# Moving one small reciprocal on VectorE: where the softmax sums are inverted in a latent attention

## The edit

In each step from 2 on VectorE takes the reciprocal ahead of the split of `ptr`, where it stood behind it. In steps 0 and 1, which have no `ptr`, it stands right behind the maximum, where it stood at the end of the step. No operation is added or dropped, and the other engines' lists are the same.

```diff
                         dve.wait_ge(*full(x))
                         dve.tensor_reduce(mxs[:, u:u + 2], psum(x)[:, :].rearrange("p (i k) -> p i k", i=2),
                                           AX_X, ALU.max, negate=True).then_inc(max_made, 1)
+                        if n < 2:
+                            dve.wait_ge(*emptied(x))
+                            dve.reciprocal(mxs[:, u + 4:u + 6], mxs[:, u + 2:u + 4]).then_inc(recip_made, 1)
                         if n > 0:
...
                     elif x[0] == "ptr":
                         b = x[2]
-                        low(ptw[b % 4][:, 1, :, :].rearrange("p k n -> p (k n)"), x, ptw_high, n - 1,
-                            ptw[b % 4][:, 0, :, :].rearrange("p k n -> p (k n)"))
                         if n < NB * G1:
                             dve.wait_ge(*emptied(("sc", n // NB, n % NB)))
                             dve.reciprocal(mxs[:, u + 4:u + 6], mxs[:, u + 2:u + 4]).then_inc(recip_made, 1)
+                        low(ptw[b % 4][:, 1, :, :].rearrange("p k n -> p (k n)"), x, ptw_high, n - 1,
+                            ptw[b % 4][:, 0, :, :].rearrange("p k n -> p (k n)"))
...
                     elif x[0] != "wo2":
                         fold_low1(x)
-                if n < 2:
-                    dve.wait_ge(*emptied(("sc", 0, n)))
-                    dve.reciprocal(mxs[:, u + 4:u + 6], mxs[:, u + 2:u + 4]).then_inc(recip_made, 1)
```

## What the kernel has to compute

```python
q_hk = (hidden_q @ Wq.T).reshape(b, s, H, K)
q_big = jnp.einsum('bshk,hkq->bshq', q_hk, w_kc_q)
q_r = jnp.einsum('bshq,hqr->bhsr', q_big, W_qr)
k_r = jnp.einsum('bld,hdr->bhlr', kv_rope, W_kr)
scores = jnp.einsum('bhsr,bhlr->bhsl', q_r, k_r)
attn = jax.nn.softmax(scores, axis=-1)
ctx_c = jnp.einsum('bhsl,bld->bhsd', attn, kv_rope)
ctx_lat = jnp.einsum('bhsd,hkd->bshk', ctx_c, w_kc_kv)
out = ctx_lat.reshape(b, s, H * K) @ Wo.T
```

## Where the time went without the edit

| | |
|---|---|
| time, median of 3 runs | 569.3 us (568.92 to 570.93) |
| profiled execution: its own time, its span | 571.33 us, 569.4 us |
| busy share of the span: PE, DVE, ACT, POOL | 95%, 63%, 48%, 27% |
| granted TensorE clock, mean | 0.997 of full |
| chain that ended last, by engine | PE 60%, DVE 27%, ACT 7%, issue 4%, DMA 1%, POOL 0% |
| latent attention, 222 to 385 us: PE busy | 156.31 of 163.00 us |
| the same from 262 to 326 us: PE busy | 64.00 of 64.00 us |
| the 30 reciprocals of L1800 | from 232.4 to 374.5 us, 155 ns each (median) |

### Its profile

How to read it: one execution, slowest core, us unless ns; L and a number is a source line. 1 busy time by engine, 2 the same in 40 slices (tenths; PEclk the granted TensorE clock), 3 DMA queues, 4 the chain that set the end, 5 groups by cost and what they waited for, 6 DMA issues and landing times.

```text
span 569.4 us, 7788 instructions
## 1 busy us (share of the span) xinstructions
PE 540.6 (95%) x2922; PEld 432.5 (76%) x2922; DVE 361.5 (63%) x732; ACT 273.2 (48%) x507; POOL 153.5 (27%) x178
## 2 busy tenths in 40 slices
PE   5999999999799999999999989989999999999997
PEld 2665666867688877789889868779987877777785
DVE  4588379968879995555475379878766343454400
ACT  4975303368757345553363464534245544563200
POOL 5140200220738014211111115300022433596000
PEclk9999899999999999999999999999999999999999
DMA  8440142170060130600420020301005341110001
GB/s 349 193 148 1 45 177 105 44 295 2 0 251 38 32 126 1 249 1 2 157 94 1 1 92 1 139 2 52 1 1 184 135 151 57 57 46 1 2 37 38
DMA packets 7381, 47.09 MB, mean 83 GB/s; under 512 B 816, under 2 KB 1072, under 8 KB 4272
## 3 DMA queue, kind: packets, MB, share of 16 engines
q1 hardware_dynamic: 7344, 46.59, 21.7%
HBM read 45.54 MB, written 1.05 MB: 82 GB/s over the span
## 4 chain that ended last, share of the span: by engine, by line
PE 60%; DVE 27%; ACT 7%; issue 4%; DMA 1%; SPq 0%; POOL 0%; DVEq 0%; ACTq 0%
PE bank L470 12%; PE bank L472 10%; PE bank L471 10%; PE bank L559 3%; PE bank L684 2%; DVE STG L1900 2%; PE bank L809 2%; PE bank L1022 2%; PE bank L1021 2%; PE bank L1020 2%; PE bank L772 2%; PE bank L733 2%; DVE CONST L1583 2%; DMA STG<-in_wq 1%; PE bank L481 1%
## 5 line engine op out<-in xcount | busy, mean ns | idle before, releaser
L2023 POOL TENSOR_SCALAR PW<-PW,CONST 128x256 f32<-128x256 f32 x64 | 30.0, 482 | 119.5 <-DVE CONST L1800 109.5
L1962 POOL TENSOR_TENSOR RING<-STG,RING 128x512 fp32r<-128x512 f32 (+1 forms) x27 | 31.7, 1200 | 78.2 <-DVE NX L1477 39.8
L1900 DVE TENSOR_TENSOR STG<-STG,bank 128x512 f32<-128x512 f32 x33 | 22.5, 682 | 33.1 <-ACT STG L1387 33.0
L1424 DVE TENSOR_TENSOR PTW<-bank,PTW 128x512 fp32r<-128x512 f32 x32 | 22.1, 690 | 32.8 <-ACT PTW L1091 32.8
L470 PE MATMUL bank<-XT,RING 128*128 128x512 f32 (+1 forms) x104 | 38.3, 368 | 2.3 <-DVE STG L1900 1.4
L1319 ACT ACTIVATE PW<-bank,CONST 128x256 f32<-128x256 f32 x32 | 15.2, 475 | 51.4 <-DVE CONST L1787 51.4
L1991 POOL TENSOR_SCALAR STG<-STG,CONST 128x512 f32<-128x512 f32 x24 | 19.6, 839 | 75.1 <-DVE CONST L1591 75.1
L471 PE MATMUL bank<-XT,RING 128*128 128x512 f32 (+1 forms) x104 | 37.2, 357 | 0.0
L472 PE MATMUL bank<-XT,RING 128*128 128x512 f32 (+1 forms) x104 | 37.1, 357 | 0.0
L684 PE MATMUL bank<-FCT,XT 128*128 128x512 f32 x128 | 31.5, 397 | 0.7 <-ACT HB L1225 0.5
L712 PE MATMUL bank<-PJT,HT 128*128 128x512 f32 x128 | 30.4, 394 | 0.3 <-issue 0.3
(11 more groups left out here) (311 smaller groups left out, 1601.3 us busy)
## 6 DMA issues: line engine op xcount, KB each, us to landing
STG<-in_queries SPq DMA_DIRECT2D x4, 2176.0 KB, 8.4
STG<-in_mlp SPq DMA_DIRECT2D x11, 704.0 KB, 4.2
STG<-in_values SPq DMA_DIRECT2D x4, 1280.0 KB, 6.3
STG<-in_fc SPq DMA_DIRECT2D x4, 1024.0 KB, 5.9
STG<-in_pj SPq DMA_DIRECT2D x4, 1024.0 KB, 4.9
STG<-in_fold_qk SPq DMA_DIRECT2D x1, 2048.0 KB, 12.1
STG<-in_fold_vo SPq DMA_DIRECT2D x1, 2048.0 KB, 7.4
WDF<-in_wd SPq DMA_DIRECT2D x2, 1024.0 KB, 7.6
```

What stands on the lines that cost most here:

```text
L1424: dve.tensor_tensor(dst, psum(x)[:, :] if src is None else src, high.bitcast(F32), ALU.subtract).then_inc(*freed(x))
L1900: dve.tensor_tensor(hh[k % 2], sg[k % 2], bank[bank_of[x] + 1][:, :], ALU.mult).then_inc(*freed(x))
L1962: last = pool.tensor_tensor(dst[:, s], raw[:, s], high[:, s].bitcast(F32), ALU.subtract)
L2023: last = pool.tensor_scalar(pw[:, b % 4, i, :], pw[:, b % 4, i, :], mxs[:, u + 4 + i:u + 5 + i], 1.0, ALU.mult, ALU.mult)
```

## Expected

The prediction took PE to bound most of the latent attention. About 1.1 us from PE's waits at two turns and 0.3 us from VectorE's list made 1.4 us gained: 567.9 us, range 566.4 to 569.2.

## Timing with the edit

Run time stayed within half a per cent, down by 0.3%.

The change takes the kernel from 569.42 to 567.9 us (medians of 19 runs each): ratio 0.997, 95% interval 0.996 to 0.998, 1.5 us gained.

A forecast was written before the change was run, and what follows sets the result against it.

The forecast's parts named there:

- The main cause: Start of the latent attention, steps 3 and 4: PE waits for POOL twice, 1.4 us together; there the change helps.
- The reciprocal fits into an idle time: VectorE, ahead of the split: the reciprocal runs while VectorE waits for the high half, 1.0 us sooner, without delaying the split.
- The second turn bounds the sum: PE's turn of step 4: it limits what both waits give, about 1.1 us of the 1.36.
- The small second gain: VectorE's list, some four steps where the reciprocal held back the next split by 0.07 us on the chain: 0.3 us.
- The way to the other side: VectorE, waiting for the exponential, late for splits that score matmuls need, 0.07 us for most of 30 steps: 571 us.
- The gain of the two turns stayed to the end: Behind the turns PE goes on into dense query matmuls, so the 1.1 us should last to the end of the stage.

## Review

### Why the prediction was right, and where a size was off

**The main cause.** The gain is PE's wait for scaled probabilities at two turns (transposes) at the start of the latent attention, in steps 3 and 4, where PE has little other work. The reciprocal that the scaling needs stood behind a split that waits for ScalarE (1.56 us of idle time on VectorE in step 2); ahead of it, it comes 1.14 us sooner. With only the three reciprocals that these turns hang on moved (steps 0 to 2), the kernel took 568.09 us against 569.39, most of the change's gain; with only the 29 others moved it took 569.2 us, which this median can't tell from no change. From the first turn to the last, PE's trace gained 1.17 us with the three alone, 0.34 us with the 29 alone and 1.44 us with all.

**The reciprocal fits into an idle time.** The prediction had it run while VectorE waits for ScalarE's high half, 1.0 us sooner, without delaying the split. After the change it starts at 229.12 us, 0.04 us behind the end of the exponential's last read, and the split starts 0.03 us behind ScalarE's copy. Counted from the turn of step 2, the reciprocal of step 2 comes 1.14 us sooner, of which 0.07 us are the step's own earlier start, and the turn that hangs on it follows it by 1.24 us as before.

**The second turn bounds the sum.** The prediction took 1.1 us rather than both waits. The runs show it: with the reciprocals of steps 0 and 1 alone moved, the first wait vanished and the second grew from 0.69 to 1.51 us, and of 0.84 us only 0.07 were left at the next turn. With the move ahead of the split alone, the turn of step 4 gained 0.85 us; both parts together, 1.14 us, and 0.44 us of wait remain. The parts don't add: behind the other part the early steps are worth 0.29 us (1.14 - 0.85), by themselves 0.07.

**Mis-sized: what the two waits hold.** The prediction put PE's two waits at 1.36 us together, by the idle times 0.67 and 0.69. Taken away one at a time they gave 0.84 and 0.85 us at the turn, 1.69 us together. The idle time counts from the listed end of the matmul in front. Without a wait PE lists the turn's start 0.16 us before that end: at 227.75, where the matmul in front runs from 227.63 for 0.28, so to 227.91. A wait costs that overlap too. The forecast didn't suffer, since the bound was the reciprocal and not the waits. That the forecast of 567.9 us met the median to the last digit is luck: it took 1.4 us off 569.3, the runs 1.5 us off 569.42.

**The small second gain.** The prediction expected about 0.3 us where the next split stood 0.07 us behind the reciprocal on the chain, in some four steps. PE gained 0.30 us from the turn of step 4 to the last. It shows in few places: 0.12 us at the second group's first scores (250.99 us before), 0.13 us at the fourth group's (336.21 us before, where PE's wait for the split of `QP` went from 1.02 to 0.90 us), each two such delays in a row; the remainder is small gains and losses behind them. Elsewhere the 0.07 us are given back at VectorE's next wait. Behind the last turn, too, PE's wait for the split of the contexts (`CC`) grows, from 1.59 to 1.71 us, and 1.38 of the 1.44 us are left: so the second gain is worth 0.24 us, a little under the forecast. PE's rows at these two places, before:

```profile
336.21 0.36 PE L470 MATMUL bank<-KVT,QP 128*128 128x256 f32 x1 [1.02 <-DVE QP L1424]
...
378.00 0.50 PE L470 MATMUL bank<-WO,CC 128*128 128x512 f32 x1 [1.59 <-DVE CC L1424]
```

and after:

```profile
332.73 0.36 PE L470 MATMUL bank<-KVT,QP 128*128 128x256 f32 x1 [0.90 <-DVE QP L1424]
...
374.52 0.50 PE L470 MATMUL bank<-WO,CC 128*128 128x512 f32 x1 [1.71 <-DVE CC L1424]
```

About how soon one operation follows another on VectorE the Trainium skill says (VectorE: DVE Perf Modes, section "The DRAIN you can't avoid") that the next operation doesn't start before the pipeline has emptied, but that one that is not held starts earlier. The trace agrees with the second half: the split at 330.57 us stands 0.07 us behind the start of a reciprocal listed with 0.15 us.

**The way to the other side.** The forecast of a slower end, splits held up by a VectorE that waits for the exponential, didn't come: counted from the turn of step 2, no split behind a moved reciprocal starts later, as ScalarE's order has the exponentials ahead of the high half.

The gain of the two turns stayed to the end, as forecast: with the reciprocals of steps 0 to 2 alone moved it was 1.15 us at the second of these turns and 1.17 us at the last. PE is dense behind them (busy 64.00 of 64.00 us from 262 to 326 us), which fits; that this is the reason was not tested.

### What to carry to other kernels

Look for a short operation on an in-order engine that stands behind a long one, while the engine first sits idle for something that the short one doesn't need: it can fill the idle time for nothing. What that is worth is not the consumer's wait (POOL's for this reciprocal went from 109.5 to 108.3 us, in sum nearly nothing), but the wait of the busiest engine behind it, here two of 32 turns. Where that engine waits twice in a row, ask which of the producers bounds the second wait: taking away the first alone may bring nothing, and two halves of a change must then be judged together.

### What the runs showed of the hardware that was not expected

**VectorE's products of 128x1024 got faster with the change, and it brought nothing at the end.** In four of the last group's steps VectorE and POOL each make lag matrices from two inputs in SBUF. Before, VectorE's took 1.90, 2.76, 1.95 and 2.63 us; after, 1.22, 1.74, 1.22 and 1.33 us. POOL's took 1.90 us each throughout. VectorE's and POOL's rows of the last of them in the timeline of before:

```profile
357.45 1.90 POOL L2031 TENSOR_TENSOR LAGL<-CONST,LAG 128x1024 fp32r<-128x1024 f32 x1
...
357.81 2.63 DVE L1764 TENSOR_TENSOR LAGL<-CONST,LAG 128x1024 fp32r<-128x1024 f32 x1
...
361.34 0.69 DVE L1424 TENSOR_TENSOR CC<-bank,CC 128x512 fp32r<-128x512 f32 x1 [0.23 <-ACT CC L1091]
```

and of after:

```profile
352.72 1.90 POOL L2031 TENSOR_TENSOR LAGL<-CONST,LAG 128x1024 fp32r<-128x1024 f32 x1
...
354.37 1.33 DVE L1764 TENSOR_TENSOR LAGL<-CONST,LAG 128x1024 fp32r<-128x1024 f32 x1
...
357.90 0.69 DVE L1424 TENSOR_TENSOR CC<-bank,CC 128x512 fp32r<-128x512 f32 x1 [1.19 <-ACT CC L1091]
```

Before, POOL's product lay over 1.54 us of VectorE's (357.81 to 359.35); after, over 0.25 us (354.37 to 354.62), as the earlier reciprocal lets POOL scale and go on sooner. In before, after and the four kernels with a part of the move, wherever such a product overlaps one of POOL's, the time less the overlap is 1.08 to 1.09 us, as if VectorE got nothing done under POOL's; without any overlap one takes 1.22 us. The products are short wherever the reciprocals of these steps were moved (1.21 to 1.74 us) and long where they were not (1.90 to 2.76 us). VectorE then waits 1.19 us for the context's high half in place of 0.23, so none of the 1.30 us reaches PE; with the reciprocals of steps 0 to 2 alone moved the products stayed long, and those turns' gain was the same. The Trainium skill (GPSIMD Engine Reference, section "Specifications") says that GpSimd shares its SBUF interfaces with VectorE and collides with instructions that have two SBUF inputs; the trace agrees, with VectorE the one that waits.

**Near two microseconds come and go ahead of the attention.** The profiled execution of before, in stretches of 2 us (PE, PEld, DVE, ACT, POOL busy, clock granted to TensorE, DMA share, GB/s):

```profile
57.00:59.00 2.00, 0.87 (x8) 0.87 (x9) 2.00 (x3) 0.18 (x1) 0.31 (x1) 0.99 0.00 0
59.00:61.00 2.00, 2.00 (x6) 0.97 (x4) 0.08 (x1) 0.98 (x2) 1.58 (x6) 0.50 0.00 0
61.00:63.00 2.00, 2.00 (x8) 1.06 (x7) 0.00 (x0) 0.00 (x0) 1.61 (x6) 0.66 0.00 0
63.00:65.00 2.00, 2.00 (x19) 1.87 (x18) 0.00 (x0) 1.27 (x4) 0.00 (x1) 1.00 0.00 0
```

The granted clock was 0.50 from 59 to 61 us, the lower of its two levels (1.2 of 2.4 GHz), behind a stretch in which PE was busy 0.87 of 2.00 us, and was back at 1.00 by 63 us. After has 1.00 throughout, with PE busy 1.25 of 2.00 us from 57 to 59. The run with only the reciprocals of steps 0 and 1 moved shows the dip as well (0.62 and 0.52), and its span is 569.2 us. What decides it from run to run is open. In the profiled execution of before PE lost 1.7 us over it: the matmuls in which it begins start 0.4 us later than after's (58.13 against 57.75 us), those behind it 2.1 us later (62.47 against 60.40 us). That is larger than the effect studied here, which is why the traces were compared from the turn of step 2. It weighs on the medians as well: a mean granted clock of 0.997 or less, as in these two traces, stands beside 5 of the 12 times with only the reciprocals of steps 0 and 1 moved, and beside 5 of the 35 times of before taken with them. Among the other times the medians agree with the traces: before 569.32 us, with the reciprocals of steps 0 to 2 alone moved 568.07, and with the 29 others alone 568.88, where six of the eight times lie below all but one of before's 30. So the times, too, point to the small second gain.
